# Graph attention on one core: the step's scan moves behind the weighing, and the weights' exponential becomes two instructions

## The diff under test

On VectorE, within one step, the old order was: scores of the second half, accumulation of the second half, shift, scan, weighing of both halves. The new order is: scores, shift, accumulation, weighing of both halves, scan. ScalarE's exponential of the weights is two instructions, one for each half, each with its own waits and its own signal. On TensorE the matmul that puts the negated scores into `m_ps` moves from just before the maxima are brought to the edges to just before the tops are brought to the nodes.

```diff
-        merged, fell, brought, shifted, weighed, rescaled = (f.sem(n) for n in ("merged", "fell", "brought", "shifted", "weighed", "rescaled"))
-        queried, multiplied, weighted, summed, added, q_taken = (
-            f.sem(n, 2) for n in ("queried", "multiplied", "weighted", "summed", "added", "q_taken"))
+        merged, fell, brought, shifted, rescaled = (f.sem(n) for n in ("merged", "fell", "brought", "shifted", "rescaled"))
+        queried, multiplied, weighed, weighted, summed, added, q_taken = (
+            f.sem(n, 2) for n in ("queried", "multiplied", "weighed", "weighted", "summed", "added", "q_taken"))
@@ VectorE
-                    if st.real(-2):
-                        accumulate(st, 1)
                     if st.real(-1):
                         n = st.n(-1)
                         dve.wait_ge(brought, f.at(brought, n))
                         dve.wait_ge(weighed, f.at(weighed, n, back=1))
                         V.tensor_reduce(shift[:], m_ps.rearrange("p t c h -> p t h c"), AX.X, ALU.add).then_inc(shifted, 1)
+                    if st.real(-2):
+                        accumulate(st, 1)
+                    if st.real(-1):
+                        n, r = st.n(-1), st.slot(-1)
+                        for a in range(2):
+                            dve.wait_ge(weighed, f.at(weighed, n, a))
+                            w = ws_ps[:, a, :].rearrange("p (t h) -> p t h", h=HEADS)
+                            x = kv[r][:, a * B:a * B + B, D:KV].rearrange("p t (h e) -> p t h e", e=HD + 1)
+                            V.tensor_tensor(x, x, w.unsqueeze(3).to_broadcast([P, B, HEADS, HD + 1]), ALU.mult).then_inc(weighted, 1)
                     if st.real():
                         n, r = st.n(), st.slot()
                         dve.wait_ge(s_turned, f.at(s_turned, n))
...
                         V.tensor_tensor_scan(run[:], resets[r][:], sT_ps, NEG, ALU.add, ALU.max).then_inc(ran, 1)
-                    if st.real(-1):
-                        n, r = st.n(-1), st.slot(-1)
-                        dve.wait_ge(weighed, f.at(weighed, n))
-                        for a in range(2):
-                            w = ws_ps[:, a, :].rearrange("p (t h) -> p t h", h=HEADS)
-                            x = kv[r][:, a * B:a * B + B, D:KV].rearrange("p t (h e) -> p t h e", e=HD + 1)
-                            V.tensor_tensor(x, x, w.unsqueeze(3).to_broadcast([P, B, HEADS, HD + 1]), ALU.mult).then_inc(weighted, 1)
@@ ScalarE
-                        act.wait_ge(added, f.at(added, n, 1, back=1))
-                        act.wait_ge(weighted, f.at(weighted, n, 1, back=1))
                         act.wait_ge(shifted, f.at(shifted, n))
-                        A.activation(ws_ps, shift[:].rearrange("p (a t) h -> p a (t h)", a=2), ACT.Exp, scale=-1.0).then_inc(weighed, 1)
+                        for a in range(2):
+                            act.wait_ge(weighted, f.at(weighted, n, a, back=1))
+                            act.wait_ge(added, f.at(added, n, a, back=1))
+                            A.activation(ws_ps[:, a, :], shift[:, a * B:a * B + B, :].rearrange("p t h -> p (t h)"), ACT.Exp, scale=-1.0).then_inc(weighed, 1)
@@ TensorE
                         pe.wait_ge(fell, f.at(fell, n, back=1))
+                        pe.wait_ge(shifted, f.at(shifted, n, back=1))
+                        T_.matmul(m_ps[:, :, 3, :], minus_ident[:], sg[st.n_slot(2, -1)][:], start=True, stop=True)
                         if not first:
...
                         pe.wait_ge(merged, f.at(merged, n))
                         pe.wait_ge(shifted, f.at(shifted, n, back=1))
                         parts = high(mn[r][:].rearrange("p c a h -> p (c a h)")).rearrange("p c (a h) -> p c a h", a=2)
-                        T_.matmul(m_ps[:, :, 3, :], minus_ident[:], sg[st.n_slot(2, -1)][:], start=True, stop=True)
```

## What the kernel has to compute

```python
for l in range(L):                       # L = 3
    q_dst = Q[dst]
    kt = _typed_transform(K[src], W_E[l], edge_type)
    scores = jnp.sum(q_dst * kt, axis=-1) / scale
    scores = scores * mu[l].T[edge_type]
    m = jax.ops.segment_max(scores, dst, num_segments=N)
    m = jnp.maximum(m, -1000000000.0)
    e = jnp.exp(scores - m[dst])
    s = jax.ops.segment_sum(e, dst, num_segments=N)
    w = e / (s[dst] + 1e-10)
    agg = jax.ops.segment_sum(V[src] * w[..., None], dst, num_segments=N)
    ...
```

## Where the time went without the edit

| | value |
|---|---|
| time, median of 3 | 11,862.72 us |
| profiled execution, own time | 11,873.01 us |
| its span in the trace | 11,871.3 us |
| busy in the span: TensorE (PE) / VectorE (DVE) / GpSimd (POOL) / ScalarE (ACT) | 77% / 63% / 53% / 30% |
| busy in 4,200 to 5,100 us (second attention): PE / DVE / POOL / ACT | 822.58 / 772.65 / 617.43 / 523.92 us |
| granted TensorE clock in that stretch | 0.94 |
| same in 2,250 to 3,150 us (first attention) | 798.90 / 772.27 / 568.17 / 486.54 us, clock 0.93 |
| steps in 4,200 to 5,100 us (count of the shift's sum, L1091) | 77, so 11.7 us each (11.6 by the 78 of other lines) |

### Profiler output for the unedited kernel

How to read it: one execution, slowest core, us unless ns; L and a number is a source line. 1 busy time by engine, 2 the same in 40 slices (tenths; PEclk the granted TensorE clock), 3 DMA queues, 4 the chain that set the end, 5 groups by cost and what they waited for, 6 DMA issues and landing times. The chain is left out here.

```text
span 11871.3 us, 214078 instructions
## 1 busy us (share of the span) xinstructions
PE 9119.7 (77%) x59287; PEld 7648.1 (64%) x59287; DVE 7490.4 (63%) x16010; ACT 3607.0 (30%) x8325; POOL 6276.7 (53%) x6340
## 2 busy tenths in 40 slices
PE   0000768998797799998977999989268988999799
PEld 0000547777685577776855777768168888888687
DVE  6701668888665788886657888855556665544322
ACT  0000445555323455553234555532000000000122
POOL 0876756666456566664565666645157777000000
PEclk9999979999899899998998999989589999555799
DMA  1001466666313577773136777721222238211101
GB/s 36 19 2 47 149 174 197 199 197 196 95 47 114 175 205 206 206 205 82 46 126 179 205 207 205 205 69 43 79 49 34 35 34 33 37 39 40 40 29 44
DMA packets 887778, 1285.17 MB, mean 108 GB/s; under 512 B 322701, under 2 KB 617741, under 8 KB 886963
## 3 DMA queue, kind: packets, MB, share of 16 engines
q0 software_dynamic: 340992, 678.58, 24.0%
q1 hardware_dynamic: 485730, 552.53, 15.1%
q10 hardware_dynamic: 60880, 52.10, 1.3%
HBM read 1150.60 MB, written 299.18 MB: 122 GB/s over the span
## 5 line engine op out<-in xcount | busy, mean ns | idle before, releaser
L988 POOL DMA_INDIRECT attend_kv<-kv_table,attend_stage x2048 | 2043.2, 998 | 1031.2 <-issue 1001.7
L988 POOL DMA_INDIRECT attend_first_kv<-kv_table,attend_first_stage x1024 | 1021.5, 998 | 577.8 <-issue 554.8
L1616 POOL DMA_INDIRECT maxima_gb<-h_table,maxima_stage x1120 | 1065.5, 951 | 368.7 <-issue 326.4
L1676 PEld LDWEIGHTS maxima_spread_ps<-ident,maxima_gb 128*128 128x128 f32 x8960 | 1194.8, 193 | 42.8
L1676 PE MATMUL maxima_spread_ps<-ident,maxima_gb 128*128 128x128 f32 x8960 | 1197.1, 277 | 0.0
L1177 PE MATMUL attend_sums_ps<-attend_kv,attend_to_node 128*128 128x264 f32 x4096 | 1153.0, 429 | 31.6 <-DVE attend_kv L1105 21.1
L159 POOL DMA_INDIRECT gnn_edges<-gnn_rec_kept,gnn_pos_kept x832 | 887.6, 1067 | 281.8 <-issue 268.2
L1636 DVE TENSOR_REDUCE maxima_mt<-maxima_spread_ps 128x4 f32<-128x512 f32 x1120 | 701.4, 683 | 453.6 <-PE maxima_spread_ps L1676 380.7
L1177 PEld LDWEIGHTS attend_sums_ps<-attend_kv,attend_to_node 128*128 128x128 f32 x4096 | 793.0, 203 | 187.4 <-issue 48.7
L1167 PE MATMUL attend_q_ps<-attend_qs,attend_to_edge 128*128 128x256 bf16 x6144 | 838.6, 291 | 74.6 <-ACT attend_to_edge L1128 73.5
L1167 PEld LDWEIGHTS attend_q_ps<-attend_qs,attend_to_edge 128*128 128x128 bf16 x6144 | 627.7, 106 | 273.1 <-issue 110.7
(11 more groups left out here) (461 smaller groups left out, 19936.8 us busy)
## 6 DMA issues: line engine op xcount, KB each, us to landing
kv_table<-project_kp SPq DMA_DIRECT2D x100, 780.0 KB, 3.6
group_sums<-attend_acc SPq DMA_DIRECT2D x512, 132.0 KB
attend_to_edge<-gnn_rows SPq DMA_DIRECT2D x256, 256.0 KB
kv_table<-project_first_kp SPq DMA_DIRECT2D x50, 780.0 KB, 3.4
maxima_dst_rows<-gat_rows SPq DMA_DIRECT2D x140, 256.0 KB, 3.4
route_dst_rows<-gat_rows SPq DMA_DIRECT2D x140, 256.0 KB, 3.3
group_sums<-attend_first_acc SPq DMA_DIRECT2D x256, 132.0 KB, 1.9
attend_first_to_edge<-gnn_rows SPq DMA_DIRECT2D x128, 256.0 KB, 4.7
```

The source lines that it names most:

```text
L988: pool.indirect_dma_start(out=kv[r][:, t, :], out_offset=None, in_=k.KT, in_offset=bass.IndirectOffsetOnAxis(ap=stage[r][:, t:t + 1], axis=0),
L1616: pool.indirect_dma_start(out=gb[r][:, t, :], out_offset=None, in_=k.HT, in_offset=bass.IndirectOffsetOnAxis(ap=stage[r][:, t:t + 1], axis ...
L1676: op = nc.tensor.matmul(spread_ps[:, t, h * P:(h + 1) * P], gb[r][:, t, GW + h:GW + h + 1].to_broadcast([P, P]), k.ident[:], start=False, ...
```

## Forecast, written ahead of the run

VectorE and TensorE were taken to alternate as the limit in 384 attention steps. About 90 us over 256 steps at mean clock 0.94, plus 10 us in the first pass, led to 11,960 us, slower, range 11,790 to 12,110.

## Timing with the edit

Change in run time: +1.8%.

The changed kernel takes 12,070.66 us (median of 4 runs, 12,055.77 to 12,106.15) against 11,865.58 us for the kernel before (median of 4, 11,862.46 to 11,869.38): ratio 1.0177, 95% interval 1.0152 to 1.0202, so 205 us slower. The profiled execution took 12,055.77 us, with a span of 12,054.1 us, 182.8 us more than before.

What follows compares the result with a forecast made beforehand.

Steps and rivals of the forecast that it cites:

- Where TensorE's transpose of the scan would stand: Attention steps: transpose about 3.65 us after the shift's sum, formerly 2.16, TensorE idle about 1.4; 7.7 us more makes 11.35.
- What the clock would cost: Later two attention passes: mean clock 0.94 makes steps 11.9 us against 11.6, +0.3 to 0.4 in 256 steps, about 90 us.
- the slack: TensorE's spare time of about 0.7 us before the shift's sum goes, so half-clock stretches are paid nearly in full.
- The first pass: First attention pass: more VectorE work between the matmuls, so gain and loss nearly cancel, +10 us.
- The other parts: Halved exponential and earlier scores' matmul cost nothing by themselves; accumulation (about 0.4 us) helps fill VectorE's 0.41 us wait.
- The way to the other side: TensorE's idle time restores full clock or absorbs half clock: steps 11.35 us against 11.6, kernel about 11,790; faster by over 0.2%: 0.26.

## Afterwards

### Why the prediction was right or wrong

The forecast was slower, 11,960 us with a range of 11,790 to 12,110. The kernel got slower, to 12,070.66 us, inside the range, but the change forecast was +97 us and the measured one is +205 us. The mechanism, TensorE waiting for the late scan, was right; the size was off by a factor of two, because what the clock takes from a step without slack was priced far too low. That the time still fell inside the range is owed to the width of the range.

**The main cause.** VectorE now scans after the weighing, and TensorE's next instruction is the transpose of that scan. TensorE therefore stands idle 1.47 us in each step (109.0 us in 74 steps), with the sums that it could have done queued behind the transpose. With the scan put back ahead of the weighing, and the other parts of the change kept, the kernel took 11,770.14 us. With the scan moved alone in the kernel before, it took 12,021.11 us (the kernel before, measured beside these three: 11,872.84). With the scan left late and TensorE's transpose moved behind the first half of the sums, it took 11,748.37 us. So it is the order on TensorE that makes the late scan costly; by itself the late scan costs nothing. About half of the 205 us is paid through this wait indirectly: with its slack gone, TensorE pays stretches at half clock in full, and in these kernels many of the stretches are three times as long.

**Where TensorE's transpose of the scan would stand: right.** The prediction put it at 3.65 us after the shift's sum, with 1.4 us of idle time ahead; measured were 3.72 and 1.49 us. It put the stretch from there to the last matmul that the shift's sum needs at 7.7 us; measured were 7.62 us. A step at full clock was to take 11.35 us by this; the step read from the trace takes 11.47 us (3.72 + 7.62 + 0.13). The 0.13 us from the end of the matmul to the start of VectorE's sum is what the prediction's sum left out. In the step that it read, VectorE was idle not only for the 0.41 us ahead of the scan but also twice for 0.17 us between the small instructions of the merge; nothing in the sum hangs on that.

**What the clock would cost: the step that failed.** The prediction held the mean clock at 0.94 and stretched TensorE's part of the step by it, to 11.9 us (3.65 + 7.7 / 0.94 gives 11.84): +0.3 to 0.4 us in each step of the second and third pass, about 90 us. Measured were 12.30 us in the second pass (1562.1 / 127) and 12.52 us in the third, against 11.63 and 11.62, so +0.67 and +0.90, together 199 us. These have three parts.

- The steps under 12 us, undisturbed by the clock, went from 11.15 to 11.45 us: 77 us in both passes. The prediction had +0.19 us for this, and measured was +0.30.
- Once in four steps TensorE's loop turns, and TensorE pauses 0.41 us between the transpose and the sums. With the slack gone such a step takes 11.88 us at full clock: some 25 us in both passes. The prediction had no term for it.
- The rest, about 97 us, is half clock: from 121 us (103 steps that were 1.17 us longer than their neighbours) to 218 us. A stretch of 3.4 us at half clock cost 1.17 us before (12.32 - 11.15), as TensorE had slack, and 1.67 us after (13.55 - 11.88). That the slack would be missing the prediction said, but it priced it by a mean. And stretches of 10.2 us appeared, in up to every fourth step, which cost 5.0 us each: 16 x 5.0 + 23 x 5.0 = 195 of the 218 us.

Inside the loop, nothing in the profile before pointed at long stretches. At its end something did: the last step of the second and of the third pass takes 14.04 us and lies in a stretch at half clock of some 20 us (5,474 to 5,494 us and 7,822 to 7,843 us). Ahead of and at the start of the first of these TensorE had been idle for 1.46, 0.60 and 0.81 us.

**The first pass: nearly nothing, as forecast, but by another way.** The forecast was +10 us, as VectorE has more to do there; it was 12 us less. The steps under 12 us went from 11.82 to 11.76 us. The granted clock rose from 0.93 to 0.99, and the steps above 12 us fell from 62 to 31, of which 24 are the loop's turn at full clock (12.19 us). So the half clock nearly went away, which the prediction had not forecast for this pass.

**The other parts: forecast at nothing, but what they do depends on where the scan stands.** With the scan early, the accumulation moved between shift and scan fills VectorE's wait, and with the earlier matmul and the halved exponential beside it the kernel takes 11,770.14 us, 0.9% under the kernel before: a gain that went unseen. With the scan late they cost something: the scan moved alone costs 148 us, the whole change 205. The three were tried only together in this, so the shares are open. The scores' matmul was also put back alone: the steps under 12 us stayed at 11.44 us, and the kernel took 12,136.51 us, with more of the long stretches (56 in the second and third pass instead of 39).

**The way to the other side** was that idle time on TensorE brings the full clock back. In the first pass it came: the three kernels in which TensorE waits for the scan were granted 0.99, 0.98 and 0.97 there, the kernel before 0.93 and the two with the wait taken away 0.92 and 0.93. In the second and third pass it did not: the granted clock went from 0.94 to 0.93 and 0.92.

What stays open is why many stretches at half clock are three times as long (10.2 us instead of 3.4) in the kernels where TensorE waits for the scan. All three kernels with that wait of about 1.45 us (the changed one, the one with the scan moved alone, the one with the scores' matmul put back) have 18 to 56 steps over 15 us in the second and third pass; the kernel before and the two with the wait taken away have none. In the three, every step over 13 us inside a pass is the one at the loop's turn, where the wait and the pause of 0.4 us stand close together. Which of the two decides, or something else, was not tried.

### What to carry to other kernels

When an instruction is moved back on one engine to fill a short wait there, look at which instruction of another engine waits for it and what stands behind that one in the order: here 0.41 us won on VectorE was paid with 1.47 us on TensorE, because work that was ready stood behind the wait. The remedy is to move the waiting instruction behind the ready work as well, which turned 1.8% slower into 1.0% faster. And when two engines run close to even, the mean of their slack is the wrong price for a clock that drops in stretches: lay the stretches over single steps, and count how much of each the slack hides.

### What the runs showed of the hardware

Clock and work locked together. In the changed kernel the stretches at half clock begin in every fourth step, the one at the turn of the loop of four steps. In the second pass they are first of 10.2 us (steps of 16.9 us that begin at 4106, 4157, 4209, 4260 us and on), from 4413 to about 4800 us short ones of 3.4 us (steps of 13.5 us), then three turns have none, and from 4983 us they are long again (steps of 16.9 us), all with the same instructions. In the first of these long steps, TensorE was idle from 4108.4 to 4109.9 us, worked for 0.24 us, was idle for 0.42 us, and had been back at work for 0.9 us when the clock fell from 2.4 to 1.2 GHz at 4111.4 us; it was busy all through the stretch. In the kernel before, 52 and 51 of 127 steps in the second and third pass were longer, by 1.2 us. And two kernels with the same step of 11.45 us at full clock, the changed one and the one with the scores' matmul put back, held 39 and 56 of the long stretches in these two passes, and their profiled runs took 12,055.77 and 12,133.81 us.
